# A causal attention stage written out quad by quad, with maxima of two heads from paired banks and the diagonal masked by GpSimd

## What was changed

The loop over quads becomes straight code with constants in every wait. An MX step takes two heads of one query tile: two matmuls into two neighbouring banks, their two diagonal masks behind them, and one reduction over both banks; so there are 80 MX steps to a quad in place of 160, and the four banks serve as two pairs, aligned to an even bank, with single-bank steps between them. The S matmuls lose their mask matmul; instead, once the four exponentials of a diagonal unit are done, one GpSimd select writes zeros over the upper triangle of its 128x128 blocks of the four heads, and the values matmul of that unit waits for it. One of GpSimd's early steps is planned four blocks later, and a wait of ScalarE on the key copy is added at the end.

```diff
+        ALIGN, CUT = LAG - 0.5, LAG + 7
...
-                        for hd in range(4):
-                            for c in range(g + 1):
-                                k0, k1 = width * c // (g + 1) * P, width * (c + 1) // (g + 1) * P
-                                add(m_at(done), "MX", g, t, hd, c, k0, k1, item)
+                        for c in range(g + 1):
+                            k0, k1 = width * c // (g + 1) * P, width * (c + 1) // (g + 1) * P
+                            for pair in range(2):
+                                add(m_at(done), "MX", g, t, pair, c, k0, k1, item)
                                 item += 1
-                                done += (k1 - k0) / P / 4
+                                done += (k1 - k0) / P / 2
...
+                        if kt >= 4 * g:
+                            add(at + 0.49 * min(4, 4 * g + 4 - kt), "CAUSAL", g, kt)
...
-            placed, users = [], []
+            placed, last, cursor, quad = [], [None] * 4, 0, 0
+            of = lambda step: "T" if step[2] in ("TQ", "TK") else step[2]
             for step in steps:
-                if step[2] in ("TQ", "TK", "MX", "TB", "TO", "YT", "WC", "P1", "P2", "P3", "P4"):
-                    placed.append((step, len(users) % 4, users[-4] if len(users) > 3 else None))
-                    users.append(step)
+                if step[0] > quad * BLOCKS + ALIGN:
+                    cursor, quad = 0, quad + 1
+                if step[2] == "MX":
+                    cursor += cursor % 2
+                    bank = cursor % 4
+                    pair = [last[bank], last[bank + 1]]
+                    same = None not in pair and of(pair[0]) == of(pair[1])
+                    placed.append((step, bank, [max(pair, key=steps.index)] if same else pair))
+                    last[bank] = last[bank + 1] = step
+                    cursor += 2
+                elif step[2] in ("TQ", "TK", "TB", "TO", "YT", "WC", "P1", "P2", "P3", "P4"):
+                    bank = cursor % 4
+                    placed.append((step, bank, [last[bank]]))
+                    last[bank] = step
+                    cursor += 1
                 else:
-                    placed.append((step, None, None))
+                    placed.append((step, None, []))
...
-        def a0_window(eng, act_on, start):
-
-            a0_walk(eng, act_on, start, LAG)
-            with eng.Fori(0, QUADS - 1) as q:
-                a0_walk(eng, act_on, BLOCKS + LAG, 2 * BLOCKS + LAG, lambda quad: q + (quad - 1))
-            a0_walk(eng, act_on, 3 * BLOCKS + LAG, 5 * BLOCKS)
+                    act_on(eng, quad, kind, args, bank, [(b[1], *b[2:]) for b in before_it if b])
...
-        MXS, SS = 160, 160
+        MXS, SS = 80, 160
...
-            pe.wait_ge(exp0_done, SS * quad + 4 * u + 4 + CREDIT)
+            if kt >= 4 * g:
+                pe.wait_ge(causal_done, 16 * quad + kt + 1)
+            else:
+                pe.wait_ge(exp0_done, SS * quad + 4 * u + 4 + CREDIT)
...
-                g, t, hd, c, k0, k1, item = args
-                if t == hd == c == 0:
+                g, t, pair, c, k0, k1, item = args
+                if t == pair == c == 0:
                     pe.wait_ge(qm_done, 8 * quad + 2 * g + 2)
                     pe.wait_ge(tqk_done, 8 * quad + 2 * g + 2)
-                o = ps[:, bank, 0:k1 - k0]
+                w = k1 - k0
                 diag = k1 == (g * GT + t + 1) * P
-                last = nc.tensor.matmul(o, qT_m[:, g % 2, hd, t * P:(t + 1) * P], kT_m[:, k0:k1], start=True, stop=not diag)
+                for i in range(2):
+                    last = nc.tensor.matmul(ps[:, bank + i, 0:w], qT_m[:, g % 2, 2 * pair + i, t * P:(t + 1) * P], kT_m[:, k0:k1], start=True, stop=not diag)
                 if diag:
-                    last = nc.tensor.matmul(o[:, k1 - k0 - P:], cmaskT[:], identb[:], start=False, stop=True)
+                    for i in range(2):
+                        last = nc.tensor.matmul(ps[:, bank + i, w - P:w], cmaskT[:], identb[:], start=False, stop=True)
                 last.then_inc(mx_ps, 1)
...
-                    diag = kt >= 4 * g
-                    last = nc.tensor.matmul(ps[:, 4 + i % 3, jd * P:], keys, queries[:, jd * P:], start=True, stop=not diag)
-                    if diag:
-                        last = nc.tensor.matmul(ps[:, 4 + i % 3, jd * P:(jd + 1) * P], identb[:], cmaskT[:], start=False, stop=True)
-                    last.then_inc(s0_ps, 1)
+                    nc.tensor.matmul(ps[:, 4 + i % 3, jd * P:], keys, queries[:, jd * P:], start=True, stop=True).then_inc(s0_ps, 1)
...
-                nc.vector.tensor_reduce(out=mx0[:, g % 2, t, hd, c:c + 1], in_=ps[:, bank, 0:k1 - k0], axis=AX.X, op=ALU.max).then_inc(mx_done, 1)
+                nc.vector.tensor_reduce(out=mx0[:, g % 2, t, 2 * pair:2 * pair + 2, c:c + 1], in_=ps[:, bank:bank + 2, 0:k1 - k0], axis=AX.X, op=ALU.max).then_inc(mx_done, 1)
...
+            elif kind == "CAUSAL":
+                g, kt = args
+                jd, u = a0_jd(g, kt), a0_unit(g, kt)
+                wait_apart(pool, exp0_done, SS * quad + 4 * u + 4 + CREDIT, pool_turn)
+                diagonal = prob[:, (u % 2) * 4:(u % 2) * 4 + 4, jd * P:(jd + 1) * P]
+                nc.gpsimd.affine_select(out=diagonal, in_=diagonal, compare_op=ALU.is_ge, fill=0.0, base=0,
+                                        pattern=[[0, 4], [1, P]], channel_multiplier=-1).then_inc(causal_done, 1)
...
-            a0_window(pe, a0_pe_step, EARLY)
+            a0_walk(pe, a0_pe_step, EARLY, 5 * BLOCKS)
```

More of the change, by code:

```diff
@@ L270, in program @@
         y1t_ps = sem("y1t_ps")
+        pe_turn = sem("pe_turn")
+        qm_done = sem("qm_done")
         mask_step = sem("mask_step")
-        qm_done = sem("qm_done")
         bm_done = sem("bm_done")
+        causal_done = sem("causal_done")
         raw_done = sem("raw_done")
@@ L1045, in a0_steps @@
                     tb = end + 4
-                    build = max(tb - 2 * BLOCKS, base - 56 + 4 * g) if g < 3 else base + 12
+                    build = max(tb - 2 * BLOCKS, base - 52 + 4 * g) if g < 3 else base + 12
                     add(build, "RAW", g)
@@ L1050, in a0_steps @@
                     add(start - 7 if g else base, "TK", g)
-                    done = before[g]
                     add(start - 6, "MASK", "TQ", g, 0)
                     add(start - 5, "MASK", "TQ", g, 1)
+                    done = before[g]
                     for t in range(GT):
                         width = g * GT + t + 1
-                        for hd in range(4):
-                            for c in range(g + 1):
-                                k0, k1 = width * c // (g + 1) * P, width * (c + 1) // (g + 1) * P
-                                add(m_at(done), "MX", g, t, hd, c, k0, k1, item)
+                        for c in range(g + 1):
+                            k0, k1 = width * c // (g + 1) * P, width * (c + 1) // (g + 1) * P
+                            for pair in range(2):
+                                add(m_at(done), "MX", g, t, pair, c, k0, k1, item)
                                 item += 1
-                                done += (k1 - k0) / P / 4
+                                done += (k1 - k0) / P / 2
                     add(end - 0.01, "MC", g)
@@ L1104, in program, with a0_walk, a0_wait_user @@
         EARLY = -50
-        def a0_walk(eng, act_on, first, last, quad_of=lambda quad: quad):
+        def a0_walk(eng, act_on, first, last):
             for (at, quad, kind, *args), bank, before_it in a0_order:
                 if first <= at < last:
-                    act_on(eng, quad_of(quad), kind, args, bank, before_it and (quad_of(before_it[1]), *before_it[2:]))
-        def a0_window(eng, act_on, start):
-            a0_walk(eng, act_on, start, LAG)
-            with eng.Fori(0, QUADS - 1) as q:
-                a0_walk(eng, act_on, BLOCKS + LAG, 2 * BLOCKS + LAG, lambda quad: q + (quad - 1))
-            a0_walk(eng, act_on, 3 * BLOCKS + LAG, 5 * BLOCKS)
+                    act_on(eng, quad, kind, args, bank, [(b[1], *b[2:]) for b in before_it if b])
         MX_CREDIT = 1000
-        MXS, SS = 160, 160
+        MXS, SS = 80, 160
         def a0_wait_bank(pe, before_it):
-            if before_it is None:
-                return
-            quad, kind, g, *rest = before_it
+            for quad, kind, g, *rest in before_it:
+                a0_wait_user(pe, quad, kind, g, rest)
+        def a0_wait_user(pe, quad, kind, g, rest):
             if kind == "MX":
@@ L1298, in a0_act_step @@
             elif kind == "P2":
+                act.wait_ge(kts_done, 4 * QUADS)
                 pre_act_logits(act, f0b_r, bank, lg_a0)
@@ L1304, in a0_dve_step @@
             if kind == "MX":
-                g, t, hd, c, k0, k1, item = args
+                g, t, pair, c, k0, k1, item = args
                 dve.wait_ge(mx_ps, MXS * quad + item + 1)
```

(12 more changed lines are left out.)

## What the kernel has to compute

```python
x = x + 0.5 * _L0_ffn_ref(_layernorm(x, axis=-1), ...)
x = x + _L0_attn_ref(_layernorm(x, axis=-1), ...)      # the change is here
x = x + 0.5 * _L0_ffn_ref(...)
...
def _L0_attn_ref(x, Wq_down, ...):
...
    scores = jnp.einsum('bhqd,bhkd->bhqk', q, k) * scale
    causal = jnp.tril(jnp.ones((t, t), dtype=bool))
    scores = jnp.where(causal[None, None], scores, -jnp.inf)
    att = jax.nn.softmax(scores, axis=-1)
    y = jnp.einsum('bhqk,bhkd->bhqd', att, v)
    y = y.transpose(0, 2, 1, 3).reshape(b, t, c)
    return y @ Wc
```

## Where the time went without the edit

| what | before |
|---|---|
| time, median of 3 runs | 1620.74 us (1618.34 to 1624.32) |
| time of the profiled execution, and its span | 1618.77 us, 1617.0 us |
| TensorE, VectorE, ScalarE, GpSimd busy | 91%, 71%, 60%, 23% |
| maxima of the first attention, L1307 (VectorE), 640 of them | 352.5 us busy, from 274.6 to 772.8 us |
| exponentials, L1287 (ScalarE), 640 | 304.1 us busy |
| longest idle of TensorE from 440 to 480 us, and from 560 to 600 us | 3.28 us at 453.45, 3.48 us at 587.29 |
| head-masked copy on GpSimd, L1365, 128x512, one | 0.693 us |
| select on GpSimd, L1831, 128x128 fp32, one | 0.293 us |

### Its profile

One profiled execution on the slowest core, in us unless ns is written; L12 is line 12 of the kernel. 1 busy time (PEld: TensorE's weight loads), 2 busy tenths in 40 slices (PEclk: granted clock), 3 DMA queues, 4 the chain that ended last, 5 costly groups with the idle time before them and its releaser, 6 DMA issues.

```text
span 1617.0 us, 25550 instructions
## 1 busy us (share of the span) xinstructions
PE 1465.1 (91%) x7612; PEld 1032.7 (64%) x7612; DVE 1140.1 (71%) x2429; ACT 965.1 (60%) x1647; POOL 374.1 (23%) x470
## 2 busy tenths in 40 slices
PE   4999996999999999999989999878988799878887
PEld 3787774555555555555557787666766588766666
DVE  6567776976766767677327778778787677867765
ACT  3678862166666666666768888644543355444454
POOL 7000003223132130310000002844443000034444
PEclk9999997999999999999989999989998799999999
DMA  6111100000000000000003111122221100022222
GB/s 190 37 40 53 40 27 1 1 1 2 1 3 1 1 3 1 1 1 1 1 28 125 47 52 40 66 79 78 104 80 59 39 13 19 28 79 80 104 79 79
DMA packets 23949, 68.08 MB, mean 42 GB/s; under 512 B 2592, under 2 KB 13088, under 8 KB 19552
## 3 DMA queue, kind: packets, MB, share of 16 engines
q1 hardware_dynamic: 23120, 66.67, 11.9%
q10 hardware_dynamic: 720, 0.04, 0.0%
HBM read 65.26 MB, written 1.44 MB: 41 GB/s over the span
## 4 chain that ended last, share of the span: by engine, by line
PE 68%; DVE 18%; ACT 6%; issue 6%; POOL 1%; DVEq 0%; DMA 0%; ACTq 0%; POOLq 0%
PE ps L457 12%; PE ps L458 11%; PE ps L459 11%; PE ps L1199 9%; PE ps L1177 9%; PE ps L1157 9%; DVE hs L936 3%; DVE mx L1307 2%; ACT hs_hi L880 2%; DVE xn L433 1%; PE ps L1574 1%; DVE hs_lo L912 1%; PE ps L1201 1%; PE ps L1179 1%; DVE nt L419 1%
## 5 line engine op out<-in xcount | busy, mean ns | idle before, releaser
L1307 DVE TENSOR_REDUCE mx<-ps 128x1 f32<-128x512 f32 (+3 forms) x640 | 352.5, 605 | 136.2 <-PE ps L1177 84.5
L1287 ACT ACTIVATE prob<-ps 128x512 f32<-128x512 f32 (+3 forms) x640 | 304.1, 535 | 152.4 <-PE ps L1199 75.4
L1177 PE MATMUL ps<-kT_m,qT_m 128*128 128x512 f32 (+3 forms) x640 | 231.2, 429 | 4.5 <-POOL qT_m L1365 1.9
L724 ACT ACTIVATE h<-ps,b1T 128x512 f32<-128x512 f32 x256 | 165.7, 682 | 74.6 <-PE ps L459 65.0
L735 DVE TENSOR_TENSOR h_lo<-h,h_hi 128x1024 fp32r<-128x1024 f32 x128 | 158.8, 1242 | 46.1 <-ACT h_hi L729 45.9
L1177 PEld LDWEIGHTS ps<-kT_m,qT_m 128*128 128x128 f32 x640 | 117.7, 197 | 111.6 <-DVE mx L1307 89.0
L912 DVE TENSOR_TENSOR hs_lo<-hs,hs_hi 128x512 fp32r<-128x512 f32 x136 | 121.3, 892 | 86.5 <-ACT hs_hi L880 85.5
L834 POOL TENSOR_TENSOR sgw<-sg,cwb1a 128x512 f32<-128x512 f32 x64 | 87.6, 1372 | 302.0 <-ACT sg L898 300.1
L1157 PE MATMUL ps<-prob,vq 128*32 128x512 f32 (+3 forms) x1280 | 149.9, 541 | 0.0
L880 ACT ACTIVATE hs_hi<-hs 128x512 fp32r<-128x512 f32 x136 | 85.7, 630 | 102.9 <-DVE hs L936 95.3
L729 ACT ACTIVATE h_hi<-h 128x1024 fp32r<-128x1024 f32 x128 | 135.8, 1061 | 6.3
(11 more groups left out here) (231 smaller groups left out, 2933.2 us busy)
## 6 DMA issues: line engine op xcount, KB each, us to landing
cwb<-cwd SPq DMA_DIRECT2D x32, 512.0 KB, 3.5
cwb1a<-cwd SPq DMA_DIRECT2D x16, 1024.0 KB, 4.7
cwb1b<-cwd SPq DMA_DIRECT2D x16, 1024.0 KB, 4.7
wraw<-in_W SPq DMA_DIRECT2D x16, 256.0 KB, 3.3
m1raw<-in_m SPq DMA_DIRECT2D x1, 3264.0 KB, 11.8
tabq<-in_rope SPq DMA_DIRECT2D x8, 256.0 KB, 3.1
tabk<-in_rope SPq DMA_DIRECT2D x4, 512.0 KB, 4.3
a0raw<-in_a0down SPq DMA_DIRECT2D x1, 1536.0 KB, 11.1
```

Of the source, the lines that this page charges most:

```text
L724: nc.scalar.activation(h[:, c, :], ps[:, c, :], ACT.Gelu, bias=b1T[:, e * CH + c:e * CH + c + 1]).then_inc(h_done, 1)
L1177: last = nc.tensor.matmul(o, qT_m[:, g % 2, hd, t * P:(t + 1) * P], kT_m[:, k0:k1], start=True, stop=not diag)
L1287: nc.scalar.activation(prob[:, (u % 2) * 4 + hd, jd * P:], ps[:, 4 + i % 3, jd * P:], ACT.Exp, scale=SCALE0).then_inc(exp0_done, 1)
L1307: nc.vector.tensor_reduce(out=mx0[:, g % 2, t, hd, c:c + 1], in_=ps[:, bank, 0:k1 - k0], axis=AX.X, op=ALU.max).then_inc(mx_done, 1)
```

## Measured

Change in run time: +1.2%.

The changed kernel takes 1641.67 us (median of 4 runs, 1640.16 to 1644.32), against 1622.53 us for the kernel before (4 runs). The ratio is 1.0117 with a 95% interval of 1.0091 to 1.0143: it is slower by some 19 us. The profiled execution has a span of 1638.4 us.

What follows compares the result with a forecast made beforehand. TensorE was taken as the bound where both passes overlap, VectorE at the start. Masks 22, loop turns 9 and reductions 7, less 6 for select waits, gave 32 us saved, so 1589 us, range 1566 to 1613 us.

Steps and rivals of the forecast that it cites:

- TensorE sets the pace once both passes overlap, and a dropped mask matmul is worth 0.10 us: Both passes overlapping: dropping 256 mask matmuls at 0.10 us gives 26 us, less some 4 in the ScalarE-paced last stretch: 22 us.
- The select takes 0.6 us and seldom holds anything up: GpSimd's select on diagonal units: perhaps 0.6 us or more for four blocks; 64 waits of 0.1 us cost 6 us.
- The strongest way that the prediction saw to a slower kernel: Values matmuls wait for selects delayed by GpSimd's other steps, 0.8 us on 64 units: 51 us, about 1634 us; slower overall 0.06.
- The two turns of the loop are worth 9 us: Loop over quads written out: TensorE's idle time at both turns goes, 3.3 us in the first's stretch; 9 us for both.
- At the start half the reductions' fixed time is saved, 7 us, as VectorE is the bound: First pass alone, VectorE busy 39.93 of 40 us: some 50 fewer reductions, about 150 ns fixed each, give 7 us.
- Later the pairs tighten TensorE's wait for a bank about as much as they loosen it, so nothing is counted: After the start: fewer reductions loosen TensorE's wait for a bank, two banks held as one pair tighten it; counted as nothing.

## Looking back

### Why the prediction missed

Forecast were 1589 us in a range from 1566 to 1613, with a chance of 0.86 for faster and 0.06 for slower. Measured were 1641.67 us, against 1622.53 us before. Point by point, and with the stage meaning the time from the first maximum of this attention to its last addition into `x`:

- **TensorE sets the pace once both passes overlap, and a dropped mask matmul is worth 0.10 us: right in kind, somewhat too dear.** It was worked out from the pitch of full-width matmuls, 0.35 us with a mask and 0.23 us without. Forecast were 22 us for the masks, less 6 us for waits on GpSimd's select, 16 us in all. Measured for the two together were 13.1 us of the stage without the pairs and 13.4 us with them; by the medians 11.9 us (1615.44 to 1603.53) and 17.2 us (1658.85 to 1641.67). In the round of one quad without a turn of the loop it was 3.7 us for 64 masks (128.64 to 124.91), 0.058 us each, net of the select. The pitch of 0.35 us was read at one place; a little further on in the same timeline of before, two full-width matmuls with a mask between them stand 0.27 us apart:

```profile
705.12 0.40 PE L1199 MATMUL ps<-qT_b,xT_hi 128*128 128x512 f32 x1
705.36 0.23 PE L1201 MATMUL ps<-cmaskT,identb 128*128 128x128 bf16 x1
705.39 0.48 PE L1199 MATMUL ps<-qT_b,xT_hi 128*128 128x512 f32 x1
```

- **The select takes 0.6 us and seldom holds anything up: right.** The 64 selects took a median of 0.637 us, and in the whole stage the values matmuls and their weight loads waited for them for 3.5 us, where 6 us were forecast. The strongest way that the prediction saw to a slower kernel, values matmuls behind a late select (1634 us), is not what happened, although a slower kernel came: taking the select out made the changed kernel slower still, 1658.85 us.
- **The two turns of the loop are worth 9 us: right.** The loop written out alone gave 1615.44 against 1622.68 us, 7.2 us, and 8.3 us of the stage (564.4 to 556.1).
- **At the start half the reductions' fixed time is saved, 7 us, as VectorE is the bound: wrong.** Joint reductions are indeed cheaper, 1223 ns for two full banks in place of 2 x 685 ns. But VectorE was no longer the bound: in the 40 us from 280 us on its busy time fell from 39.93 to 31.93 us, and the way from the first maximum to the third joining of maxima took 58.4 us where it had taken 50.1 us. With the pairing undone it took 51.8 us, so the pairs cost 6.6 us here instead of saving 7 us.
- **Later the pairs tighten TensorE's wait for a bank about as much as they loosen it, so nothing is counted: this is the step that failed.** It netted two effects of which it had sized neither. With the pairing undone in the changed kernel the time fell from 1641.67 to 1603.53 us, 38.1 us, and by 40.6 us in the stage. Of these 6.6 us lie at the start, as above, and 34.0 us in what this step had put at nothing.

**The main cause of the slower kernel is the pairing of the maxima, with 40.6 us of the stage** (40.9 us where the select was left out as well), against 8.3 us saved by straight code and 13.1 us by the select: 564.4 - 8.3 - 13.1 + 40.6 = 583.6 us, the stage as measured. The 40.6 us have three parts, each the difference between two kernels. Their sizes hold for the order in which they were undone, for the parts aren't independent:

1. The joint handover, 16.5 us. Splitting it, with each mask right behind its matmul but plan and banks as they were, brought the stage from 583.6 to 567.1 us. The four banks between TensorE and VectorE hold as many columns as before, but they are freed in two pieces. A bank waits for both matmuls, both masks, and a reduction of 0.96 to 1.22 us, where its own took 0.55 to 0.69 us. Whenever a third pair is due before the reduction of the first has ended, TensorE stands: over a whole round of one quad the chain of waits went through the reductions for 12.1% of 134.87 us, through none of them before, and for 5.1% of 131.25 us with the handover split. This size is net of the dearer single reductions (VectorE busy for 90.70 us of that round in place of 86.05).
2. The plan, 17.6 us: 11.2 us for banks aligned to an even one, which leaves a bank unused 42 times, and 6.3 us for two heads issued as one step between the second pass's matmuls. In the same round the chain through ScalarE's exponentials grew with them from 2.1% of 126.74 us to 4.8% of 131.25 us, and that through the reductions from 2.9% to 5.1%: more of the chain runs through both engines.
3. The order of the pieces, 6.5 us, with single banks: with the loop over pieces of keys outside the heads the stage went from 543.0 to 549.5 us. Where pairs are handed over it has the other sign: turned back in the changed kernel, the stage went from 583.6 to 586.9 us.

The parts of 2 and 3 are measured as sizes. Why a skipped bank or a step of two heads brings these waits about, and why the order changes its sign, stays open.

The saving on which the pairing rested is real, and lay where there was no use for it: of a round of 128.35 us VectorE was busy for 90.71. The Trainium skill puts the overhead of a VectorE operation on PSUM at about 125 ns (Perfetto Trace Analysis, Optimizing Scalar/DVE Operations), and says that grouping "can improve throughput if the engine is saturated". By that figure a pair would save about 125 ns, an estimate; the trace has 147 ns, 2 x 685 less 1223. The condition is what counts here: VectorE was saturated only at the start, 39.93 of 40 us before.

For TensorE the same page asks that independent groups rotate through different PSUM banks, so that the evacuation of one overlaps the next group's matmuls (Optimizing Tensor Performance, Matmuls). The runs agree: with two heads to a step and the same four banks, one round took 128.20 us where each bank came free alone in a plain ring, 131.25 us where the banks were dealt as aligned pairs and came free alone, and 134.87 us where they came free as pairs.

### What to carry to other kernels

When two steps of a pipeline are joined to save fixed time, count the buffers between the engines in units of the handover: four banks freed one by one are a ring of four, and the same four freed in pairs a ring of two. A saving on an engine that has gaps was worth nothing here, and if it is bought with a coarser release the engine that has none pays for it; before joining, ask whether TensorE gets to the next pair sooner than matmuls, masks and the joint reduction of the last but one are over. If VectorE's reductions do have to be cheaper, split the release first and see whether anything is left to win. And judge the parts of such a change apart: here two of three were gains and hidden by the third, and without it the kernel takes 1603.53 us against 1622.68 us before.

### What the runs showed of the hardware

**A coarser handover went with a lower clock of TensorE.** At the start of the stage, from 280 to 320 us, where only the first pass runs, the granted clock was 0.91 of full speed before, with TensorE idle for 2.7 of 40 us. With the pairs it was 0.63, a mean between the two levels of 1.2 and 2.4 GHz that lies nearer to the lower, with TensorE idle for 5.2 us. With the handover split it was 0.80, with the pairs undone 0.84, and with the loop written out alone 0.85. A pair of 512-column matmuls then reads

```profile
298.64 1.22 PE L1193 MATMUL ps<-kT_m,qT_m 128*128 128x512 f32 x2 [0.46 <-DVE mx L1321]
```

in the timeline of the changed kernel, where two take 0.73 us at full clock (at 700.06 us in the same timeline). VectorE was idle for 8 us of those 40. But the lower clock alone does not explain what the pairs cost at the start. From the first maximum to the third joining of maxima, the changed kernel took 58.4 us at a mean clock of 0.72. With pairs kept and the order of the pieces turned back it took 57.1 us at 0.80, with the handover split 52.6 us at 0.84, and with the pairs undone 51.8 us at 0.87. So at nearly the same clock, 0.80 and 0.84, pairs handed over jointly took 4.5 us more than banks handed over singly, though these two kernels differ in the order of the pieces too. The stretches read, for the changed kernel, for the one with the order turned back, and for the one with the handover split:

```profile
277.96:336.36 58.40, 49.01 (x173) 27.28 (x173) 47.95 (x53) 7.80 (x17) 17.08 (x29) 0.72 0.00 1
```

```profile
279.63:336.77 57.14, 45.07 (x174) 25.40 (x175) 47.66 (x52) 7.94 (x17) 17.14 (x29) 0.80 0.00 1
```

```profile
279.36:331.97 52.61, 47.65 (x174) 27.68 (x174) 50.14 (x101) 7.75 (x17) 17.09 (x29) 0.84 0.00 1
```

That the waits lowered the clock is likely but not shown. The Trainium skill describes TensorE going short of work again and again while its results cycle through PSUM banks, with the clock swinging between its two levels (TensorE: Matmul & The Clock Gate, A second HAM failure mode: psum-queue depth-cycling). The trace agrees at the start of the stage, 0.63. With pairs kept and the order of the pieces turned back TensorE was idle for more of the same 40 us, 8.6 us, and the clock was 0.80; and from 440 to 480 us in the changed kernel the trace does not agree, for there TensorE was idle for 3.0 of 40 us and kept a clock of 1.00.

**A part that nobody touched varies.** Behind the stage the same layers took 776.8 to 784.1 us in ten profiled executions of ten kernels. That is as much as some of the differences asked after here; turning back the order of the pieces in the changed kernel added 10.8 us by the medians and 3.3 us in the stage.
